# Three float16 passes in place of float32 products, streamed conditioning weights and new instruction orders in a two-layer conditioned transformer

### What is the reference?

```python
# layer 0
tp = swiglu(c @ w_t1 + b_t1) @ w_t2 + b_t2
shift1, scale1, shift2, scale2 = jnp.split(tp, 4, axis=-1)
h = rmsnorm(x, g1) * (1 + scale1) + shift1
x = x + mha_rope(h, w_qkv, b_qkv, w_ao, b_ao)
h = rmsnorm(x, g2) * (1 + scale2) + shift2
x = x + (swiglu(h @ w_fc + b_fc)) @ w_fo + b_fo         # w_fc: 256 x 2048
# layer 1
mod = silu(c) @ ada_w.T + ada_b                          # 1536 columns
shift_a, scale_a, gate_a, shift_m, scale_m, gate_m = jnp.split(mod, 6, axis=1)
h = layernorm(x) * (1 + scale_a) + shift_a
x = x + gate_a * attention(h, padding_mask, ...)
h = layernorm(x) * (1 + scale_m) + shift_m
x = x + gate_m * (gelu_tanh(h @ fc1_w.T + fc1_b) @ fc2_w.T + fc2_b)   # fc1: 256 x 1024
```

### Which lines change?

- The qkv products of both layers, the fc products of both layers and the fo products of layer 1 take float16 operands: each weight and each activation is a high part plus a low part, and three products (high by high, high by low, low by high) are summed. The fo products of layer 0 and the output projections stay float32.
- The weights arrive in float32 in staging buffers. ACT writes the high part, POOL subtracts for the low part (steps `w`). The layer-1 weights reuse the staging buffers, so their loads wait for the splits of layer 0. For activations ACT and DVE both compute h, and DVE subtracts for the low part (step `lo`).
- The conditioning products have the vector (padded to 32 columns) as the stationary operand and stream the weights in four column tiles of the array; the result lies in rows and is turned back by PE transposes (`line`).
- GELU is one ACT function, computed twice (float32 and float16); DVE subtracts. The steps `xs`, `sq`, `arg`, `tanh` and `hid` of layer 1 go.
- The conditioning vector, the columns of biases and the qkv bias are loaded from ACT's queue; the order on SP's queue changes, and w_t2 comes in four parts.
- All engine orders are new; PE's has more `warm` steps near the start.

```diff
-            weights["qkv", layer] = sb(f"w_qkv{layer}", [P, KT, 3 * D])
-            weights["fc", layer] = sb(f"w_fc{layer}", [P, KT, (2 - layer) * HID])
+            weights["qkv", layer] = sb(f"w_qkv{layer}", [P, 2, KT, 3 * D], F16)
+            weights["fc", layer] = sb(f"w_fc{layer}", [P, 2, KT, (2 - layer) * HID], F16)
...
+                if stream == "w":
+                    pool.wait_ge(sem(f"w_{kind}{layer}_hi"), n + 1)
+                    src, (hi, lo) = split(kind, layer, n)
+                    for c in range(0, src.shape[-1], TOK):
+                        ins = pool.tensor_tensor(lo[:, c:c + TOK], src[:, c:c + TOK], hi[:, c:c + TOK], ALU.subtract)
...
+                if stream == "w":
+                    act.wait_ge(sem(f"{kind}{layer}_{n}_in"), 16)
+                    src, (hi, lo) = split(kind, layer, n)
+                    act.activation(hi, src, ACT.Copy).then_inc(sem(f"w_{kind}{layer}_hi"), 1)
...
+                elif kind == "gelu":
...
+                        act.activation(wide[stream][:, n % 2, j * TOK:(j + 1) * TOK], src, ACT.Gelu_apprx_tanh,
+                                       bias=b_col[:, FC1_B + m:FC1_B + m + 1])
+                        act.activation(parts16[stream][0][:, m], src, ACT.Gelu_apprx_tanh,
+                                       bias=b_col[:, FC1_B + m:FC1_B + m + 1]).then_inc(sem(f"{stream}_gelu"), 1)
...
+                elif kind == "lo":
...
+                    dve.tensor_tensor(h[stream][:, 1, n], h32[stream][:, n], h[stream][:, 0, n], ALU.subtract).then_inc(
+                        sem(f"{stream}_lo"), 1)
...
-                def small(dst, w, vec, n, signal):
-                    for m in range(n):
-                        for k in range(KT):
-                            ins = pe.matmul(dst[:, m * SEQS:(m + 1) * SEQS], w[k][:, m * P:(m + 1) * P], vec[:, k],
+                def streamed(dst, w, vec, width, signal):
+                    for k in range(KT):
+                        for j in range(4):
+                            ins = pe.matmul(dst[QUAD * j:QUAD * (j + 1), 0:width], vec[:, k], w[k][:, j * width:(j + 1) * width],
                                             start=(k == 0), stop=(k == KT - 1))
...
-                return [(weights["fc", layer][:, k, m * P:(m + 1) * P], h[stream][:, k]) for k in range(KT)]
...
+                        for k in range(KT):
+                            for e in range(2):
+                                pe.matmul(dst, w[:, e, k, rows], x16[:, 0, k], start=(k + e == 0), stop=False)
+                        for k in range(KT):
+                            if n + j == 0:
+                                pe.wait_ge(sem(f"{stream}_lo"), KT * job + k + 1)
+                            ins = pe.matmul(dst, w[:, 0, k, rows], x16[:, 1, k], start=False, stop=(k == KT - 1))
```

More of the change, by code:

```diff
@@ L38 @@
 ROWS = 64
+QUAD = 32
+CHUNK = 1024
 MAX_SLOT, MASK_SLOT = 3 * HD, 3 * HD + 2
@@ L63 @@
     "PE": """
[L64 to L78, removed]
@@ L99 @@
-        g11.fo.2 g11.fo.3
+        c00.warm.0 c00.warm.0 c00.warm.0 c00.warm.0 c00.warm.0 c00.warm.0 c00.warm.0 c00.warm.0 c00.t1.0
+        c00.line.0 c00.warm.0 c00.warm.0 c00.warm.0 c00.warm.0 c00.warm.0 c00.warm.0 c00.warm.0 c00.warm.0
+        c00.warm.0 c00.warm.0 c00.warm.0 c00.t2.0 c00.line.1 c00.warm.0 c00.warm.0 c00.warm.0 c00.warm.0
+        c00.t2.1 c00.warm.0 c00.warm.0 c00.warm.0 c00.warm.0 c00.warm.0 a00.turn_x.0 c00.warm.0 c00.warm.0
+        c00.warm.0 c00.warm.0 a00.qkv.0 c00.warm.0 a00.qkv.1 c00.ada.0 c00.line.2 a00.qkv.2 a00.qkv.3
@@ new lines @@
+        b00.st.11 b00.st.12 a01.qkv.0 a01.qkv.1 b00.st.13 a01.qkv.2 a01.qkv.3 b00.st.14 b00.st.15
+        b00.values.2 b00.values.3 b00.heads.0 a01.turn.0 a01.turn.1 a01.turn.2 b00.on_turn.0 a01.turn.3
+        b00.on_turn.1 a01.score.0 a01.score.1 a01.score.2 a01.score.3 b00.proj.0 b00.proj.1 a01.score.4
+        a01.turn.4 a01.score.5 b01.st.0 b01.st.1 b01.st.2 b01.st.3 a01.score.6 f00.turn_x.0 a01.score.7
+        b01.values.0 a01.score.8 a01.score.9 f00.fc.0 a01.turn.5 f00.fc.1 b01.st.4 b01.st.5 a01.score.10
@@ new lines @@
+        a00.hi.1 w00.fc.0 a00.keep.0 a00.keep.2 a00.keep.4 b00.exp.0 b00.exp.1 b00.exp.2 a00.keep.5
+        b00.exp.3 w00.fc.1 b00.exp.4 b00.exp.5 b00.exp.6 a00.keep.6 b00.exp.7 w00.fc.2 b00.exp.8 a00.keep.7
+        b00.exp.9 b00.exp.10 a01.h.1 a01.h.0 w00.fc.3 b00.exp.11 a01.qk.0 b00.evict.0 a01.qk.1 b00.exp.12
+        b00.exp.13 w10.qkv.0 b00.exp.14 b00.exp.15 a01.hi.0 b00.evict.1 a01.hi.1 a01.v.0 a01.keep.0
+        a01.keep.2 b00.o.0 b00.o.1 a01.keep.4 b01.exp.0 b01.exp.1 b01.exp.2 b01.exp.3 f00.h.1 f00.h.0
@@ new lines @@
+        w10.fc.0 f00.tanh.0 a01.keep.5 f00.tanh.1 b01.exp.4 b01.exp.5 f00.tanh.2 b01.exp.6 b01.exp.7
+        f00.tanh.3 a01.keep.6 f00.tanh.4 b01.exp.8 f00.tanh.5 f00.tanh.6 w10.fo.0 b01.exp.9 f00.tanh.7
+        w10.fo.1 a01.keep.7 b01.evict.0 b01.exp.10 b01.exp.11 w10.qkv.1 b01.exp.12 b01.exp.13 b01.exp.14
+        b01.exp.15 b01.evict.1 b01.o.0 a10.h.1 b01.o.1 a10.h.0 a10.hi.0 a10.hi.1 a10.keep.0 a10.v.0 f01.h.1
+        f01.h.0 a10.keep.2 f01.tanh.0 f01.tanh.1 f01.tanh.2 f01.tanh.3 a10.keep.4 f01.tanh.4 b10.exp.0
@@ L149 @@
+        b11.exp.11 a11.keep.7 b11.evict.0 b11.exp.12 b11.exp.13 b11.exp.14 b11.exp.15 f10.h.1 f10.h.0
+        b11.evict.1 b11.o.0 b11.o.1 f10.gelu.0 f10.gelu.1 f10.gelu.2 f10.gelu.3 g11.h.1 g11.h.0 g11.gelu.0
+        g11.gelu.1 g11.gelu.2 g11.gelu.3
     """,
     "Pool": """
-        c00.bias.0 a00.pow.0 a00.sin.0 a00.sin.1 a01.pow.0 b00.xb.0 a01.sin.0 b01.xb.0 a01.sin.1 f00.pow.0
-        f00.xb.0 b10.xb.0 a10.pow.0 f01.pow.0 f01.xb.0 b11.xb.0 a11.pow.0 f10.pow.0 f10.xb.0 g11.pow.0
-        g11.xb.0
+        c00.bias.0 a00.pow.0 w00.qkv.0 w00.qkv.1 a00.sin.0 a00.sin.1 w00.fc.0 b00.xb.0 a01.pow.0 w00.fc.1
@@ L154 @@
+        w00.fc.2 b01.xb.0 a01.sin.0 a01.sin.1 w10.qkv.0 w00.fc.3 f00.pow.0 w10.fo.0 f00.xb.0 w10.fc.0
+        w10.qkv.1 a10.pow.0 f01.xb.0 f01.pow.0 w10.fc.1 b10.xb.0 w10.fo.1 a11.pow.0 f10.xb.0 f10.pow.0
+        b11.xb.0 g11.xb.0 g11.pow.0
     """,
@@ L227, in build @@
         xb = [sb(f"xb{s}", [P, TT, D]) for s in range(SEQS)]
-        bn6, mv, rs, xn, h = {}, {}, {}, {}, {}
+        bn6, mv, rs, xn, h, h32 = {}, {}, {}, {}, {}, {}
         for st in "af":
             bn6[st], mv[st], rs[st] = sb(f"bn6_{st}", [P, TT, 6]), sb(f"mv_{st}", [P, TT, 2]), sb(f"rs_{st}", [P, 5, TT])
-            xn[st], h[st] = sb(f"xn_{st}", [P, TT, D]), sb(f"h_{st}", [P, KT, TOK])
-        for part in bn6, mv, rs, xn, h:
+            xn[st], h32[st] = sb(f"xn_{st}", [P, TT, D]), sb(f"h32_{st}", [P, KT, TOK])
+            h[st] = sb(f"h_{st}", [P, 2, KT, TOK], F16)
+        for part in bn6, mv, rs, xn, h, h32:
             part["g"] = part["a"]
@@ L249, in build @@
         w_ada = hidden[:].rearrange("p (k n) -> p k n", k=KT)
-        xs = {"f": sb("xs", [P, 2, 2 * TOK])}
-        hid["g"], work["g"], xs["g"] = (
-            flat_probs[:, c0 * TOK:(c0 + n) * TOK].rearrange("p (m t) -> p m t", t=width)
-            for c0, n, width in ((0, HT, TOK), (HT, 4, 2 * TOK), (HT + 4, 4, 2 * TOK)))
+        xs = {"f": sb("xs", [P, 2, TOK])}
+        half = HT * TOK // 2
+        wide, parts16 = {}, {}
+        for stream, room in (("f", hidden[:]), ("g", flat_probs)):
+            wide[stream] = room[:, 0:4 * TOK].rearrange("p (e t) -> p e t", e=2)
+            parts16[stream] = [room[:, 4 * TOK + e * half:4 * TOK + (e + 1) * half].bitcast(F16).rearrange("p (m t) -> p m t", m=HT)
+                               for e in range(2)]
         idle = sb("idle", [P, P], F16)
@@ L293, in kept, with split, __init__, add @@
                     use_bank(("turn", n))[:, 0:TOK].bitcast(F16).rearrange("p (t r c) -> p t r c", t=TT, c=P))
+        def split(name, layer, n):
+            w = weights[name, layer]
+            if name == "qkv":
+                return stage_qkv[:, n], [w[:, e, n] for e in range(2)]
+            if name == "fc":
+                cols = slice(n // 2 * CHUNK, (n // 2 + 1) * CHUNK)
+                return stage_fc[:, n], [w[:, e, n % 2, cols] for e in range(2)]
+            return stage_fc[:, 2 + n], [w[:, e, 4 * n:4 * n + 4].rearrange("p k n -> p (k n)") for e in range(2)]
         def fc_base(job):
             return FC_STEPS[0] * min(job, SEQS) + FC_STEPS[1] * max(job - SEQS, 0)
-        def gelu_base(job):
-            return FC_STEPS[1] * max(job - SEQS, 0)
         class Chain:
-            def __init__(self, eng, name, before=0):
-                self.eng, self.sem, self.n = eng, sem(name), before
-            def link(self, ins):
+            def __init__(self, eng, name):
+                self.eng, self.sem, self.n = eng, sem(name), 0
+            def add(self, ins):
                 ins.then_inc(self.sem, 1)
                 self.n = self.n + 1
+            def settle(self):
                 self.eng.wait_ge(self.sem, self.n)
+            def link(self, ins):
+                self.add(ins)
+                self.settle()
```

(147 more changed lines are left out.)

338 lines of the change are left out of this document (170 added, 168 removed).

### What does the profiler show before the change?

One profiled execution on the slowest core, in us unless ns is written; L12 is line 12 of the kernel. 1 busy time (PEld: TensorE's weight loads), 2 busy tenths in 40 slices (PEclk: granted clock), 3 DMA queues, 4 the chain that ended last, 5 costly groups with the idle time before them and its releaser, 6 DMA issues.

```text
span 234.7 us, 3546 instructions; the slowest of 8 cores (228.4 to 234.7 us)
## 1 busy us (share of the span) xinstructions
PE 210.7 (90%) x1348; PEld 139.6 (59%) x1348; DVE 134.3 (57%) x359; ACT 105.2 (45%) x203; POOL 30.2 (13%) x38
## 2 busy tenths in 40 slices
PE   1694999999999599999989999999998799898984
PEld 0654459754356377766645777774364446677863
DVE  3033044766747648775555867765349980596362
ACT  2000026135841443675524535527573686930570
POOL 6023060000307300000200200003000300003000
PEclk9995587555999979999999999999999999999999
DMA  4999999100005000000000000000000000000101
GB/s 58 308 312 300 290 316 312 44 0 0 3 10 172 1 0 0 3 0 3 1 0 0 3 0 0 3 0 0 0 4 1 3 0 0 3 0 0 45 3 45
DMA packets 7314, 13.15 MB, mean 56 GB/s; under 512 B 1272, under 2 KB 4860, under 8 KB 7298
## 3 DMA queue, kind: packets, MB, share of 16 engines
q1 hardware_dynamic: 7298, 12.93, 18.1%
HBM read 12.40 MB, written 0.53 MB: 55 GB/s over the span
## 4 chain that ended last, share of the span: by engine, by line
PE 74%; DVE 9%; ACT 5%; DMA 4%; issue 3%; SPq 2%; POOL 1%; ACTq 0%; POOLq 0%
PE pF L837 16%; PE pS L837 11%; PE pF L974 9%; PE pV L925 6%; PE pX L913 4%; PE pT L837 4%; DMA bias<-in_b_qkv 4%; PE pS L898 3%; PE pF L801 3%; PE pS L885 3%; DVE neg_max L725 3%; SPq L322 2%; PE pX L837 2%; PE pT L885 2%; PE pX L982 2%
## 5 line engine op out<-in xcount | busy, mean ns | idle before, releaser
L493 ACT ACTIVATE probs<-pX 128x512 f32<-128x512 f32 x64 | 35.6, 599 | 12.5 <-PE pX L913 12.3
L837 PE MATMUL pF<-h_f,w_fc 128*128 128x256 f32 x160 | 38.3, 388 | 0.0
L725 DVE TENSOR_REDUCE neg_max<-pS 128x2 f32<-128x512 f32 x44 | 29.3, 684 | 10.4 <-PE pS L898 6.9
L837 PEld LDWEIGHTS pF<-h_f,w_fc 128*128 128x128 f32 x160 | 29.3, 191 | 6.0 <-issue 1.3
L974 PE MATMUL pF<-w_fo,hidden 128*128 128x256 f32 x96 | 22.7, 386 | 0.0
L913 PE MATMUL pX<-qT,kT 64*128 64x256 f16 x128 | 18.6, 290 | 1.7 <-ACT probs L493 0.9
L974 PEld LDWEIGHTS pF<-w_fo,hidden 128*128 128x128 f32 x96 | 17.5, 190 | 3.3 <-issue 0.9
L925 PE MATMUL pV<-probs,v_ones 128*32 128x256 f32 x256 | 18.0, 401 | 1.0 <-ACT probs L493 0.9
L837 PE MATMUL pS<-w_qkv,h_a 128*128 128x512 f32 x32 | 18.5, 706 | 0.0
L898 PE MATMUL pS<-kT,qT 64*128 64x256 f16 x88 | 16.2, 305 | 1.0 <-ACT qT L487 0.7
L506 ACT ACTIVATE hidden<-pF,half_gate_b 128x256 f32<-128x256 f32 x16 | 7.6, 474 | 18.7 <-PE pF L837 18.7
(11 more groups left out here) (153 smaller groups left out, 348.1 us busy)
## 6 DMA issues: line engine op xcount, KB each, us to landing
w_fc<-in_fc SPq DMA_DIRECT2D x6, 512.0 KB, 12.3
w_fo<-in_fo SPq DMA_DIRECT2D x2, 1024.0 KB, 15.2
w_qkv<-in_qkv SPq DMA_DIRECT2D x4, 384.0 KB, 11.2
hidden<-in_ada SPq DMA_DIRECT2D x1, 1536.0 KB, 14.3
gate<-gates_dram SPq DMA_DIRECT2D x2, 512.0 KB, 4.4
probs<-in_t SPq DMA_DIRECT2D x1, 512.0 KB, 5.8
rope_c<-in_t SPq DMA_DIRECT2D x1, 512.0 KB, 7.2
rope_s<-in_t SPq DMA_DIRECT2D x1, 512.0 KB, 8.6
```

The costliest lines, as they stand in the source:

```text
L493: act.activation(probs[:, n % PRING].rearrange("p k t -> p (k t)"), pX[n % 2][:, :], ACT.Exp, scale=SCALE).then_inc(sem("b_exp"), 1)
L725: dve.tensor_reduce(neg_max[:, t, 2 * p + e:2 * p + e + 3:2], tiles(use_bank(("score", n))[:, :]), AX.X, ALU.max, negate=True).then_inc(se ...
L837: ins = pe.matmul(dst, l, r, start=(n == 0), stop=(n == len(pairs) - 1))
```

### How fast was the old version?

| before | value |
|---|---|
| median of 3 executions | 235.6 us (234.92 to 235.63) |
| span of the profiled execution (slowest core) | 234.7 us |
| spans of the 8 cores | 228.4 to 234.7 us |
| PE busy | 210.7 us (90%), 1348 instructions |
| DVE busy | 134.3 us (57%) |
| ACT busy | 105.2 us (45%) |
| POOL busy | 30.2 us (13%) |
| read from HBM | 12.40 MB |

### What was predicted before the run?

The prediction took TensorE, busy 210.7 of 234.7 us, to bound the kernel. Passes 20, head 8 and tail 3 us, less 2 us of costs, made 29 us saved: 206 us, between 195 and 219 us.

### Faster or slower?

Run time went down by 8.2%.

The kernel after takes 215.36 us (median of 4, 214.72 to 217.93), against 235.26 us (median of 4) for the kernel before, run beside it. The ratio is 0.918, 95% interval 0.912 to 0.924: 19.2 us faster by the ratio.

A forecast was written before the change was run, and what follows sets the result against it.

The forecast's parts named there:

- The passes: 176 qkv, fc and layer-1 fo products on TensorE: three float16 passes each save 98 to 130 ns, taken as 20 us.
- the head: Start of the kernel: earlier bias load, fewer, wider conditioning products and more warm-up were to save 8 us.
- The tail: Last GELU steps between fc and fo: fewer steps, despite each GELU computed twice on ACT, were to save 3 us.
- Splits and gaps: Low parts on DVE, weight splits on ACT and POOL, and idle gaps on TensorE were to cost 2 us.
- The rival: TensorE products: each pass costs a float32 record's 239 ns as weight loads no longer hide; near 267 us; slower given 0.05.

### Why was the prediction right in the total's direction and 9 us short?

I forecast 206 us, between 195 and 219; 215.4 us lies inside that range because the largest of four terms was right. The other three, head, tail and the costs against them, were to bring 9 us together. With the float32 products put back and all else kept, they brought between 1.3 us won and 0.8 us lost.

**The passes (predicted 20 us): right, and the main cause of the measured outcome.** I counted 176 products of 256 columns in which three float16 passes replace one float32 product, at 98 to 130 ns each. In dense stretches a product fell from 0.456 to 0.33 us, 126 ns. With the float32 products put back alone, everything else of the new kernel kept, it took 233.97 us, the same as the kernel before (ratio 0.999, 0.994 to 1.003), while the changed kernel takes 215.36 us (ratio 0.918). The passes alone are thus worth 18.9 us, nearly all of the 19.2 us that were measured.

**"With fewer, wider conditioning products and more warm-up I estimate 8 us for the head": the step that failed.** The early part was right: the key rows of the first attention job are turned at 29.7 instead of 38.5 us. But the first fc step of layer 0 begins at 82.6 us, where before it began at 85.5. That point undercounts, since by then the new order has done ten of the sixteen score steps of the second attention job. A fairer one is the end of that job's projection, 114.5 us against 125.9. Of these 11.4 us, 56 of the cheaper products explain 7.1, and a qkv step that only the kernel before has behind it by then explains 2.1; some 2 us are left for the head and all else up to there, as an estimate, in place of 8.

What the head did in place of saving 8 us: in the stretch from 35 to 75 us the clock was not cured (0.72 on average against 0.74), PE idled 5.0 us against 0.7, and it waited for steps of DVE, POOL and ACT: the maxima, the rotary products and the rows of the second attention job. The new order has put these some 13 us earlier than before, where PE has little other work; from 65 to 70 us it is busy 2.8 us. In the first 75 us the conditioning products kept PE busy 5.8 us instead of 19.6 (by the line groups), but warm-up products rose from 9.6 to 14.6 us and PE's idle time from 11.1 to 15.8 us: work was taken from an engine that then waited for others. Two single waits do not explain the missing part. With the late fc load moved ahead of the small loads the kernel took 214.9 us (ratio 0.915), and with the kT and qT copies put ahead of the weight split 215.0 us (0.912): 0.7 and 1.5 us less than the changed kernel by the ratios, both inside the intervals.

**The tail (predicted 3 us, from GELU steps that become fewer): it gained nothing.** From the end of the last projection to the end of the kernel it took 26.5 us before and 27.7 us after. The three-pass products save 6 us there (48 products), so the rest lost 7 us. Of these, 3.9 us is work only moved there: three of the four fc steps of the last but one feed-forward job (36 passes) had been hidden ahead of that projection and now follow it. PE is idle 5.2 us against 4.4, 1.5 us of it waiting for the GELU's low part. Right behind that wait the clock falls, and 17 fo passes take 3.5 us instead of 1.8. The GELU chain of the very last job, which I had priced, is indeed off the chain of waits, but the feed-forward job before it is on it.

**Splits and gaps (predicted 2 us lost): the gaps are there, the splits cost nothing measurable.** Without the split of h the kernel took 217.7 us, and without the splits of h and weights 216.3 us, no faster than the changed kernel at 215.4 us. What PE's shorter work meets is a second bound: with only one of the three passes, PE's busy time fell by another 27.8 us and the kernel's time by only 7.8 us, to 207.6 us. In the stretch from 160 to 175 us of the changed kernel DVE is busy 14.5 of 15 us. In the kernel with one pass the clock was also lower (0.85 against 0.91 on the slowest cores), so the two limits are not told apart.

**What stays open.** How the head and tail terms divide between the low clock and the waits was not settled. The granted clock is part of it: by mean clocks and spans over the executions compared, the mean core spends 26 us at 1.2 GHz in the kernel before, 33 us in the new kernel with float32 products, and 37 us in the changed kernel. So most of the 11 us, some 7, come with the new order and not with the passes. Fitted over the cores of one kernel, a microsecond more at the low clock goes with 0.2 to 0.5 us more span, so the 7 us would make 1.4 to 3.5 us. That is a correlation, and late loads are mixed into it; no run held the clock up by itself.

**The rival (each pass as dear as a float32 record, 267 us)** did not occur: a float16 weight load took 100 ns where a float32 one took 191 ns, and a pass 107 to 110 ns.

### What carries over to other kernels?

Where PE bounds, three float16 passes for one float32 product bring 126 ns for 256 columns here, and 18.9 of some 22 us (176 times 126 ns) arrived at the end. A kernel with one pass only shows how far the next bound is, before more is invested: here it took off 7.8 us more. Price a head or tail by what the engines behind PE do there: removing PE work from a stretch in which PE then waits moves the work, not the end. Compare a milestone that both orders reach with the same work done, because an early step that comes 9 us sooner (the key rows here) says little when the order after it has changed.

### What did the runs show that I had not expected?

- In the kernel without the split of h, cores with the same program and load ended at 209.8 and 217.1 us. The granted clock differed, 0.927 and 0.880, and so did the start of the first turn of x, 17.7 and 20.2 us, which hangs on a load.
- A wait of ACT for its load of 3.0 us, plain on the chain of waits, was removed without a gain outside the interval.
- One issue of a DMA held SP's queue for 10.9 us. With the small loads moved back, it was another issue, of the 256 KB w_ao weights behind the fc and fo loads, that took 10.8 us on the slowest core. Both times megabytes issued before were still on their way; that this is the reason was not tested.
